# Halving the weight pieces and spreading their loads and stores over two DMA queues in an attention and feed-forward kernel

## The chip, the cores and the metric

The kernel runs on the 8 cores of one Trainium2 chip. Each core computes one of the 8 sequences of the batch, with all weights, and no core talks to another. The metric is the device time of the slowest core in microseconds. A core has five engines with an instruction stream each: TensorE (PE), VectorE (DVE), ScalarE (ACT), GpSimd (POOL) and SyncE (SP). In this kernel only SyncE and GpSimd issue DMAs. Each works through its stream in order, and a DMA that has a semaphore to wait for holds up what stands behind it in the same stream.

## What is computed

The reference, cut to what matters (x is 8 x 2048 x 2048, the feed-forward width is 8192):

```python
def quant_input(x):                       # rows to 8 bits, kept as floats
    s = 127.0 / clip(max(abs(x), axis=-1), 1e-5)
    return clip(round(x * s), -128, 127) / s

def weight_quant(w):                      # whole matrix to -1, 0, 1
    s = 1.0 / clip(mean(abs(w)), 1e-5)
    return clip(round(w * s), -1, 1) / s

xn   = layernorm(x)
qkv  = quant_input(xn) @ wqkv.T           # 16 query heads, 4 key/value heads, head size 128
q, k = rope(q), rope(k)
att  = softmax(causal(q k^T / sqrt(128))) v
s    = quant_input(rms(att) * norm_w) @ wo.T

h    = silu(quant(xn) @ weight_quant(w_gate).T) * (quant(xn) @ weight_quant(w_up).T)
g    = silu(quant(rms(h) * ln_weight) @ weight_quant(w_down).T)
out  = x + s * g
```

`weight_quant` needs the mean of the whole matrix before it can round an element, so each of the three feed-forward weights (64 MB each in float32) is read twice from HBM.

## The kernel before

One Python function, `build_program`, lays out the instructions of all engines by hand. `p.do(engine, ...)` appends an instruction to an engine's stream, and `p.dma(queue, dst, src, waits)` appends a DMA to SyncE's ("sync") or GpSimd's ("gpsimd"). What is appended first is issued first, and each entry carries the semaphore values that it waits for. VectorE and ScalarE also wait for their own instruction before.

The stages, in order:

- **Stage one** (L440 to L514): 16 tiles of 128 rows of x. VectorE takes sums, maxima and minima, normalizes and rounds; TensorE transposes, VectorE copies the result into `qxf`, which is also stored for the last stage.
- **QKV stage** (L563 to L634): 6 blocks of 512 columns by 16 row tiles, 16 matmuls each (L574), an eviction by VectorE (L590, or L583 for the values), six instructions for the rotation, and four transposes with copies.
- **Attention** (L664 to L831): 4 query blocks of 512 rows. In each, 16 heads: the query tile is loaded on SyncE (L672), scores are computed in groups of four key chunks (L678), ScalarE takes the exponential of a group (L686), VectorE masks the last one (L696), TensorE multiplies by the values (L706), VectorE scales (L714, L717). After the 16 heads come 4 row blocks (`for j`, L732) that are normalized, rounded and transposed by VectorE and TensorE, and then the output projection (L814) with its weight `woT` loaded on GpSimd.
- **Last stage** (L877 on): 4 quarters of 512 rows. Each has 16 blocks of 512 columns with gate (L906) and up (L914) matmuls, then the rounding of h (L955 to L1024), then the down projection (L1058) and the output. The gate and up weights of a block come in two halves of 1 MB each, all four on SyncE in the order gate half 0, up half 0, gate half 1, up half 1 (L888, L894). There is one buffer for gate and one for up: a gate half waits for the last gate matmul of the block before, an up half for the last up matmul.

The preparation of the three weights is woven into this. `phase_w_gen` (L337) is a Python generator that appends one piece of 128 x 2048 elements (`WP`, L335) and yields. Its first pass loads a piece (L346) and sums absolute values (L349) into one column of `wacc`; its second pass loads the piece again (L384), compares twice (L388, L392), combines (L395) and stores 512 KB of bfloat16 (L398). Both passes have two buffers for the loaded piece. `drive_w(n)` takes n steps of the generator. Before the change it is called once per head, after the head's instructions, with n = 7 (L727), and the 390 steps end in the last query block.

The first and the second pass take their buffers like this (first pass: the buffer is free after the reduction two pieces before; second pass: after L395 two pieces before, and the output buffer after the store two pieces before):

```python
tok_d = p.dma("sync", AF.ap(wb2 + (i % 2) * WP, WP), ..., waits=[use_tok[i % 2]] + ...)   # L384
... waits=[tok_d, tv3, out_tok[i % 2]]                                                    # L388
use_tok[i % 2] = tvq = p.do("vector", ...)                                                # L395
out_tok[i % 2] = p.dma("gpsimd", tdst[ch][...], AB.ap(too + ...), waits=[tvq])            # L398
```

Of the kernel before, what the change touches and what calls it, by code (L numbers as in the profile page):

```python
# [6 lines left out]
F32 = mybir.dt.float32  # L7
# [153 lines left out]
def build_program(debug=False, phases=5, p2_qbs=4, p3_qs=4):  # L161
    nc = bass.Bass("TRN2", target_bir_lowering=False)
# [58 lines left out]
    wsc = nc.alloc_sbuf_tensor("wsc", [128, 8], F32)  # L221
    wacc = nc.alloc_sbuf_tensor("wacc", [128, 64], F32)
    wtot = nc.alloc_sbuf_tensor("wtot", [128, 1], F32)
# [11 lines left out]
    p = Plan(nc)  # L235
# [98 lines left out]

    WP = 2048  # L335

    def phase_w_gen(wT, tern_d, nrows_chunks, wide, col_mc, col_s, done_sink):  # L337
# [6 lines left out]
        for i in range(npieces):  # L344
            ch, pc = divmod(i, npieces_per_chunk)
            tok_d = p.dma("sync", AF.ap(wb_off + (i % 2) * WP, WP),  # L346
                          wsrc[ch][:, pc * WP:(pc + 1) * WP],
                          waits=[red_tok[i % 2]] + (bar_w1 if i < 2 else []))
            red_tok[i % 2] = p.do("vector", lambda e, i=i: e.reduce_sum(  # L349
                wacc.ap()[:, i:i + 1], AF.ap(wb_off + (i % 2) * WP, WP),  # L350
                axis=AX.X, apply_absolute_value=True), waits=[tok_d], inc=True,
                drain=False)
            yield
# [28 lines left out]
        for i in range(npieces):  # L382
            ch, pc = divmod(i, npieces_per_chunk)
            tok_d = p.dma("sync", AF.ap(wb2 + (i % 2) * WP, WP),  # L384
                          wsrc[ch][:, pc * WP:(pc + 1) * WP],
# [11 lines left out]
                ALU.add, ALU.add), inc=True)  # L397
            out_tok[i % 2] = p.dma("gpsimd", tdst[ch][:, pc * WP:(pc + 1) * WP],  # L398
                                   AB.ap(too + (i % 2) * WP, WP), waits=[tvq])
# [15 lines left out]
    def drive_w(n):  # L415
        for _ in range(n):
            try:
                next(w_gen)
            except StopIteration:
                return  # L420
# [9 lines left out]
    if phases >= 1:  # L430
# [9 lines left out]
        for ti in range(NT):  # L440
# [62 lines left out]
            for j in range(NF):  # L503
# [7 lines left out]
                if j == NF - 1:  # L511
                    qxt_tok[ti % 2] = tv_e
                    qxf_done[ti] = tv_e
                    last_ev = tv_e  # L514
        tv_d = p.do("vector", lambda e: e.engine_nop(), waits=[last_ev], inc=True)
        qxf_store = p.dma("gpsimd", qxf_d.rearrange("(c p) n -> p c n", p=128),
# [23 lines left out]
    if phases >= 2:  # L540
        vtok_off = AB.take(NT * 516)
        wkb_off = AB.take(2 * NF * 512)
        qev_off = AF.take(2 * 512)
        ta_off = AF.take(256)
# [18 lines left out]
        for m, (sec, bi, c0) in enumerate(OBLK):  # L563
# [6 lines left out]
            for ti in range(NT):  # L570
                qi = ti % 4
                tm = None
                for f in range(NF):
# [5 lines left out]
                        inc=(f == NF - 1))  # L579
                st_last[m % 2] = tm  # L580
                axc = st_ax.ap()[:, ti:ti + 1]
                if sec == "v":
# [53 lines left out]
        AF.give(qev_off, 2 * 512); AF.give(ta_off, 256); AF.give(tb_off, 256)  # L636
        AF.give(xt_off, 2 * 2048); AF.give(y1_off, 2048)
        AB.give(rq_off, 2 * 512); AB.give(stage_off, 4 * 2048)
# [3 lines left out]
    if phases >= 3:  # L642
# [21 lines left out]
        for qb in range(p2_qbs):  # L664
            nch = 4 * (qb + 1)
            pv_done = []
            for h in range(NH):
# [34 lines left out]
                for j in range(4):  # L702
# [22 lines left out]
                    if h == NH - 1:  # L725
                        pv_done.append(tpv)
                drive_w(7)  # L727
            dbg2_tok = None
            if debug and qb == 0:
                dbg2_tok = p.dma("gpsimd", dbg2_d, AB.ap(ob_off, 8192), waits=pv_done)  # L730
            qof_done = []
            for j in range(4):  # L732
                jj = qb * 4 + j
                obj = AB.ap(ob_off + j * 2048, 2048)
# [110 lines left out]
    if phases >= 4:  # L845
# [31 lines left out]
        for Q in range(p3_qs):  # L877
# [6 lines left out]
            for ob in range(NF):  # L884
                tok_g = []
                tok_u = []
                for hf in range(2):
# [6 lines left out]
                    tok_u.append(p.dma(  # L894
                        "sync", AB.t.ap()[:, wu_off + hf * 8 * 512:wu_off + (hf + 1) * 8 * 512]
                        .rearrange("p (c n) -> p c n", n=512),
# [146 lines left out]
            for ob in range(4):  # L1043
                dmm_last = [None] * 4
                for sl in range(4):
                    buf = wg_off if sl % 2 == 0 else wu_off
                    tok_td = p.dma("sync",
                                   AB.t.ap()[:, buf:buf + NF * 512]
# [94 lines left out]
```

How the kernel before makes its waits and increments, by code:

```python
            def body(e):  # L120
                prev = 0
                for (fn, waits, tok, drain, incn) in self.ops[eng_name]:
                    for (sem, val) in waits:
                        e.wait_ge(sems[sem], val)
                    if chain and prev > 0:
                        e.wait_ge(sems[own], prev)
                    inst = fn(e)
                    if tok is not None:
                        if drain:
                            e.drain()
                            e.nop().then_inc(sems[tok[0]], incn)
                        else:
                            inst.then_inc(sems[tok[0]], incn)
                        if chain:
                            prev = tok[1]
                    elif drain:
                        e.drain()
```

## Time and profile before

| | us |
|---|---|
| median of 2 runs | 9967.63 (9966.02 to 9969.25) |
| the profiled execution | 9955.28 |
| span of its slowest core (core 3) | 9953.7 |
| spans of the 8 cores | 9809.7 to 9953.7 |
| TensorE matmuls, VectorE, ScalarE busy | 4687.3, 3609.8, 755.4 |

The profile is of one execution, on the slowest core. "Busy" leaves out waiting. In the lists of instructions the name before "<-" is the tile written, those behind it are read; "ab" and "af" are the two large on-chip arenas (bfloat16 and float32), "quad" is the PSUM, and tg, tu and td are the prepared weights in HBM. Times that begin a line are microseconds from the start of the span. No engine is busy for more than half of the span, so shares of busy time alone do not say what sets it.

### The profile page before, as it was taken

What the parts mean: (1) busy time and instruction counts of PE and PEld (TensorE: products, weight loads), DVE (VectorE), ACT (ScalarE), POOL (GpSimd) and SP (SyncE); (2) the same over time, 40 slices, a digit from 0 to 9 for tenths busy, and PEclk for the clock granted to TensorE, in tenths of its full rate; (3) what the DMA queues carried; (4) which work ended last, traced back from release to release, by engine and by line L of the source; (5) the groups of instructions that cost most, each with busy time, mean ns of one, the idle gap of its engine ahead of it and who ended that gap; (6) DMA issues with size and microseconds to landing.
All of it is one profiled execution on the core that took longest, in us unless ns stands there. A gap on an engine that the chain in (4) does not pass through costs nothing.

```text
span 9953.7 us, 64386 instructions; the slowest of 8 cores (9809.7 to 9953.7 us)
## 1 busy us (share of the span) xinstructions
PE 4687.3 (47%) x19950; PEld 2030.6 (20%) x19950; DVE 3609.8 (36%) x5307; ACT 755.4 (8%) x722; POOL 183.4 (2%) x274
## 2 busy tenths in 40 slices
PE   1144443103111322132347854788467883868637
PEld 0011111001010111111123321333123331323213
DVE  6733334674556354535430035000430006110260
ACT  1000000000000011101210010000100001000100
POOL 0000000000000000000000000000000000000000
PEclk9987776556555655565568776888677885878858
DMA  1110014674555454435414321433124330343304
GB/s 50 58 31 17 17 34 159 206 217 91 188 191 163 108 176 179 149 91 167 118 22 124 102 85 32 154 106 114 51 68 135 119 111 25 110 139 106 102 9 152
DMA packets 562082, 1064.07 MB, mean 107 GB/s; under 512 B 17619, under 2 KB 472275, under 8 KB 506323
## 3 DMA queue, kind: packets, MB, share of 16 engines
q1 hardware_dynamic: 478836, 866.48, 27.7%
q0 software_dynamic: 82912, 193.48, 7.1%
q8 instruction: 168, 2.75, 0.1%
q14 instruction: 166, 1.36, 0.0%
HBM read 963.94 MB, written 144.70 MB: 111 GB/s over the span
## 4 chain that ended last, share of the span: by engine, by line
PE 43%; DVE 24%; DMA 22%; issue 6%; ACT 4%; DVEq 1%; SPq 1%; ACTq 0%; POOL 0%; POOLq 0%
PE quad L914 9%; PE quad L1058 9%; PE quad L906 9%; DMA ab<-tg 6%; PE quad L574 5%; ACT ab L686 3%; DMA ab<-qf 3%; PE quad L678 3%; PE quad L814 2%; DVE ab L395 2%; DMA tg<-ab 2%; DVE wacc L349 2%; DMA ab<-woT 2%; DMA ab<-wqkvT 2%; DMA td<-ab 2%
## 5 line engine op out<-in xcount | busy, mean ns | idle before, releaser
L906 PE MATMUL quad<-ab 128*128 128x512 bf16 x4096 | 1117.7, 431 | 616.8 <-DMA ab<-tg 616.8
L678 PE MATMUL quad<-ab 128*128 128x512 bf16 x640 | 284.8, 595 | 1945.0 <-DMA ab<-qf 1718.6
L931 DVE SCALAR_TENSOR_TENSOR ab<-quad,c_au,ab 128x512 bf16<-128x512 f32 x256 | 192.2, 751 | 2296.1 <-PE quad L914 2296.1
L914 PE MATMUL quad<-ab 128*128 128x512 bf16 x4096 | 969.7, 392 | 0.0
L1058 PE MATMUL quad<-ab 128*128 128x512 bf16 x4096 | 922.1, 390 | 2.7 <-DVEq L1039 2.7
L906 PEld LDWEIGHTS quad<-ab 128*128 128x128 bf16 x4096 | 425.7, 106 | 1253.2 <-issue 910.1
L686 ACT ACTIVATE ab<-quad,s128bc 128x2048 bf16<-128x2048 f32 x160 | 314.8, 1967 | 3925.3 <-PE quad L678 3925.3
L574 PE MATMUL quad<-ab 128*128 128x512 bf16 x1536 | 472.8, 478 | 165.8 <-DMA ab<-wqkvT 165.8
L349 DVE TENSOR_REDUCE wacc<-af 128x1 f32<-128x2048 f32 x192 | 438.9, 2286 | 306.9 <-DMA af<-wgT 106.5
L914 PEld LDWEIGHTS quad<-ab 128*128 128x128 bf16 x4096 | 415.1, 101 | 534.3 <-issue 130.1
L1058 PEld LDWEIGHTS quad<-ab 128*128 128x128 bf16 x4096 | 409.2, 100 | 514.4 <-issue 109.9
L1021 PE MATMUL tra<-identb,ab 128*128 128x128 bf16 x512 | 135.6, 265 | 783.3 <-DVE ab L1012 683.4
L678 PEld LDWEIGHTS quad<-ab 128*128 128x128 bf16 x640 | 68.0, 123 | 2117.2 <-issue 2113.2
L395 DVE SCALAR_TENSOR_TENSOR ab<-ab 128x2048 bf16<-128x2048 bf16 x192 | 440.1, 2292 | 20.1
L1092 DVE TENSOR_TENSOR ab<-ab 128x2048 bf16<-128x2048 bf16 x16 | 19.6, 1225 | 1053.5 <-ACTq L131 927.5
L388 DVE TENSOR_SCALAR ab<-af,wsc 128x2048 bf16<-128x2048 f32 x192 | 247.1, 1287 | 319.3 <-DMA td<-ab 106.5
L926 ACT ACTIVATE ab<-quad,c_ag 128x512 bf16<-128x512 f32 x256 | 176.0, 687 | 2411.9 <-PE quad L906 2411.9
L814 PE MATMUL quad<-ab 128*128 128x512 bf16 x1024 | 272.9, 434 | 145.0 <-DMA ab<-woT 145.0
L706 PE MATMUL pva<-ab 128*128 128x129 bf16 x1280 | 150.5, 298 | 278.0 <-DVE ab L696 268.1
L574 PEld LDWEIGHTS quad<-ab 128*128 128x128 bf16 x1536 | 179.2, 119 | 424.8 <-issue 335.3
L696 DVE TENSOR_TENSOR ab<-ab,maskb 128x512 bf16<-128x512 bf16 x256 | 91.6, 420 | 465.7 <-ACTq L131 465.1
L392 DVE TENSOR_SCALAR ab<-af,wsc 128x2048 bf16<-128x2048 f32 x192 | 246.8, 1286 | 20.7
(174 smaller groups left out, 3448.4 us busy)
## 6 DMA issues: line engine op xcount, KB each, us to landing
af<-wgT SPq DMA_DIRECT2D x128, 1024.0 KB, 6.2
af<-wuT SPq DMA_DIRECT2D x128, 1024.0 KB, 5.9
af<-wdT SPq DMA_DIRECT2D x128, 1024.0 KB, 6.8
ab<-tg SPq DMA_DIRECT2D x128, 1024.0 KB, 8.4
ab<-tu SPq DMA_DIRECT2D x128, 1024.0 KB, 10.7
ab<-td SPq DMA_DIRECT2D x64, 2048.0 KB, 8.3
af<-x SPq DMA_DIRECT2D x32, 1024.0 KB, 6.2
tg<-ab POOLq DMA_DIRECT2D x64, 512.0 KB, 7.9
```

The lines of the kernel that those rows point to most:

```text
L349: red_tok[i % 2] = p.do("vector", lambda e, i=i: e.reduce_sum(wacc.ap()[:, i:i + 1], AF.ap(wb_off + (i % 2) * WP, WP), axis=AX.X, apply_ab ...
L388: p.do("vector", lambda e, i=i, sap=sap: e.tensor_scalar(AB.ap(t1o, WP), AF.ap(wb2 + (i % 2) * WP, WP), sap, 0.5, ALU.mult, ALU.is_ge), wa ...
L392: p.do("vector", lambda e, i=i, sap=sap: e.tensor_scalar(AB.ap(t2o, WP), AF.ap(wb2 + (i % 2) * WP, WP), sap, -0.5, ALU.mult, ALU.is_gt), i ...
L395: use_tok[i % 2] = tvq = p.do("vector", lambda e, i=i: e.scalar_tensor_tensor(AB.ap(too + (i % 2) * WP, WP), AB.ap(t1o, WP), -1.0, AB.ap(t ...
L574: tm = p.do("tensor", lambda e, f=f, ti=ti, m=m, qi=qi: e.matmul(quad_ap(qi), qxf_ap(f, ti * 128, 128), AB.ap(wkb_off + (m % 2) * NF * 512 ...
L678: tmm = p.do("tensor", lambda e, c=c, cc=cc, g=g, hh=hh: e.matmul(quad_ap(cc), AB.ap(kf_off + g * 2048 + c * 128, 128), AB.ap(qft_off + (h ...
L686: texp = p.do("scalar", lambda e, grp=grp: e.activation(AB.ap(probs_off + grp * 2048, 2048), quad.ap(), ACT.Exp, scale=s128bc.ap()), waits ...
L814: tmm = p.do("tensor", lambda e, f=f, j=j, ob=ob, qi=qi: e.matmul(quad_ap(qi), AB.ap(qof_off + j * 2048 + f * 128, 128), AB.ap(wo_off + f ...
L906: tg_mm = p.do("tensor", lambda e, f=f, ti=ti, gi=gi: e.matmul(quad_ap(gi), AB.ap(qxq_off + f * 512 + ti * 128, 128), AB.ap(wg_off + f * 5 ...
L914: tu_mm = p.do("tensor", lambda e, f=f, ti=ti, ui=ui: e.matmul(quad_ap(ui), AB.ap(qxq_off + f * 512 + ti * 128, 128), AB.ap(wu_off + f * 5 ...
L931: e.scalar_tensor_tensor(AB.ap(hq_off + ti * DI + ob * 512, 512), quad_ap(ui), st_au.ap()[:, tt:tt + 1], sg, ALU.mult, ALU.mult),
L1058: "tensor", lambda e, f=f, ti=ti, fg=fg, buf=buf: e.matmul(quad_ap(ti), AB.ap(hq_off + ti * DI + fg * 128, 128), AB.ap(buf + f * 512, 512) ...
```

## The change

Five edits; the rest of the kernel stays.

1. `WP` goes from 2048 to 1024: 128 pieces per pass and weight, each of half the size. `wacc` gets 128 columns.
2. In both passes the loads alternate between SyncE (even pieces) and GpSimd (odd pieces). The stores of the second pass alternate the other way round: GpSimd for even pieces, SyncE for odd ones.
3. The generator's steps are taken at more places: 2 after each tile of stage one, 1 after each group of 16 matmuls in the QKV stage (ahead of its eviction), 9 instead of 7 after each head, and 6 ahead of each row block of the output projection. For room, three buffers of stage one are given back ahead of the QKV stage instead of behind it.
4. The up weights are loaded on GpSimd instead of SyncE.
5. The odd slices of the down weight are loaded on GpSimd instead of SyncE.

```diff
-    wacc = nc.alloc_sbuf_tensor("wacc", [128, 64], F32)
+    wacc = nc.alloc_sbuf_tensor("wacc", [128, 128], F32)
-    WP = 2048
+    WP = 1024
@@ first pass
-            tok_d = p.dma("sync", AF.ap(wb_off + (i % 2) * WP, WP),
+            tok_d = p.dma(("sync", "gpsimd")[i % 2], AF.ap(wb_off + (i % 2) * WP, WP),
                           wsrc[ch][:, pc * WP:(pc + 1) * WP],
                           waits=[red_tok[i % 2]] + (bar_w1 if i < 2 else []))
@@ second pass
-            tok_d = p.dma("sync", AF.ap(wb2 + (i % 2) * WP, WP),
+            tok_d = p.dma(("sync", "gpsimd")[i % 2], AF.ap(wb2 + (i % 2) * WP, WP),
                           wsrc[ch][:, pc * WP:(pc + 1) * WP],
                           waits=[use_tok[i % 2]] + ((bar_w2 + [tv3]) if i < 2 else []))
...
-            out_tok[i % 2] = p.dma("gpsimd", tdst[ch][:, pc * WP:(pc + 1) * WP],
+            out_tok[i % 2] = p.dma(("gpsimd", "sync")[i % 2], tdst[ch][:, pc * WP:(pc + 1) * WP],
                                    AB.ap(too + (i % 2) * WP, WP), waits=[tvq])
@@ stage one, after each of 16 tiles
+            drive_w(2)
@@ ahead of the QKV stage
+        AF.give(xt_off, 2 * 2048); AF.give(y1_off, 2048)
@@ QKV stage, after each of 96 groups of 16 matmuls
                 st_last[m % 2] = tm
+                drive_w(1)
@@ attention, after each head
-                drive_w(7)
+                drive_w(9)
@@ attention, row blocks of the output projection
             for j in range(4):
+                drive_w(6)
@@ last stage, up weights
                     tok_u.append(p.dma(
-                        "sync", AB.t.ap()[:, wu_off + hf * 8 * 512:wu_off + (hf + 1) * 8 * 512]
+                        "gpsimd", AB.t.ap()[:, wu_off + hf * 8 * 512:wu_off + (hf + 1) * 8 * 512]
@@ last stage, down weights
-                    tok_td = p.dma("sync",
+                    tok_td = p.dma(("sync", "gpsimd")[sl % 2],
```

## Rows read from the trace of the kernel before

**Rows 1.** Busy us by stage (instructions), TensorE clock, DMA share, GB/s: stage one, attention.
```profile
0.00:475.00 475.00, 76.34 (x290) 33.80 (x290) 324.26 (x652) 45.44 (x73) 1.96 (x7) 1.00 0.14 42
...
1550.60:5251.70 3701.10, 888.79 (x4492) 442.41 (x4492) 1877.65 (x2110) 353.28 (x224) 161.50 (x240) 0.56 0.49 150
```

**Rows 2.** Chain of waits, first pass: start us, length us, what.
```profile
1570.57 6.14 DMA af<-wgT
```

**Rows 3.** Timeline of the second pass: start, busy us, engine, instruction [idle <-releaser].
```profile
1973.78 0.46 SPq L111 DMA_DIRECT2D ab<-qf  x1
...
2022.08 2.29 DVE L395 SCALAR_TENSOR_TENSOR ab<-ab 128x2048 bf16<-128x2048 bf16 x1
2024.50 0.33 SPq L111 DMA_DIRECT2D af<-wgT  x1
2024.96 0.53 POOL L111 DMA_DIRECT2D tg<-ab  x1 [6.61 <-DVE ab L395]
2024.97 0.73 SPq L111 DMA_DIRECT2D ab<-qf  x1
2027.07 1.29 DVE L388 TENSOR_SCALAR ab<-af,wsc 128x2048 bf16<-128x2048 f32 x1 [2.71 <-DMA tg<-ab]
...
2034.52 1.86 PE L678 MATMUL quad<-ab 128*128 128x512 bf16 x4 [42.54 <-DMA ab<-qf]
...
2039.56 1.43 DVE L696 TENSOR_TENSOR ab<-ab,maskb 128x512 bf16<-128x512 bf16 x4
...
2045.09 1.29 DVE L388 TENSOR_SCALAR ab<-af,wsc 128x2048 bf16<-128x2048 f32 x1
```

**Rows 4.** Waits of SyncE's queue, 1990 to 2090: us in total, times, longest.
```profile
SPq L124 <- DVE ab L395: 90.0, 13, 10.5
```

**Rows 5.** Groups of instructions by line: busy us, mean ns | idle before, releaser.
```profile
L395 DVE SCALAR_TENSOR_TENSOR ab<-ab 128x2048 bf16<-128x2048 bf16 x192 | 440.1, 2292 | 20.1
L349 DVE TENSOR_REDUCE wacc<-af 128x1 f32<-128x2048 f32 x192 | 438.9, 2286 | 306.9 <-DMA af<-wgT 106.5 <-DMA af<-wdT 99.4 <-DMA af<-wuT 95.1
...
L388 DVE TENSOR_SCALAR ab<-af,wsc 128x2048 bf16<-128x2048 f32 x192 | 247.1, 1287 | 319.3 <-DMA td<-ab 106.5 <-DMA tu<-ab 98.6 <-DMA tg<-ab 86.4
...
L1005 DVE TENSOR_SCALAR af<-ab,h_sp 128x4096 f32<-128x4096 bf16 x32 | 75.3, 2353 | 5.6 <-DVEq L131 3.8
...
L590 DVE TENSOR_SCALAR af<-quad,c_ax 128x512 f32<-128x512 f32 x80 | 60.1, 751 | 511.8 <-PE quad L574 511.8
```

**Rows 6.** DMA issues in 5000:5010 and in 4870:4880: count, KB, us to landing.
```profile
ab<-qf SPq DMA_DIRECT2D x1, 128.0 KB, 2.1
...
td<-ab POOLq DMA_DIRECT2D x1, 512.0 KB, 2.9
```

**Rows 7.** DMA issues of the whole span: count, KB, median us to landing.
```profile
af<-x SPq DMA_DIRECT2D x32, 1024.0 KB, 6.2
...
ab<-woT POOLq DMA_DIRECT2D x32, 1024.0 KB, 12.5
```

**Rows 8.** Chain of waits, a head without weight pieces: two groups of scores.
```profile
4877.48 1.88 PE quad L678 x4
...
4881.68 1.88 PE quad L678 x4
```

**Rows 9.** Timeline of the last stage, from one block of 512 columns to the next.
```profile
5294.47 0.36 SPq L111 DMA_DIRECT2D ab<-tg  x1
...
5297.93 0.36 SPq L111 DMA_DIRECT2D ab<-tu  x1
...
5298.38 0.53 SPq L111 DMA_DIRECT2D ab<-tg  x1
...
5300.58 2.90 PE L906 MATMUL quad<-ab 128*128 128x512 bf16 x8 [2.79 <-DMA ab<-tg]
5307.71 3.57 PE L906 MATMUL quad<-ab 128*128 128x512 bf16 x8 [4.23 <-DMA ab<-tg]
5311.07 3.85 PE L914 MATMUL quad<-ab 128*128 128x512 bf16 x16
```

More of the change, by code:

```diff
@@ L636, in build_program @@
         AF.give(qev_off, 2 * 512); AF.give(ta_off, 256); AF.give(tb_off, 256)
-        AF.give(xt_off, 2 * 2048); AF.give(y1_off, 2048)
         AB.give(rq_off, 2 * 512); AB.give(stage_off, 4 * 2048)
```

## The prediction

> **What bounds the kernel now.** I read the span in the table, 9953.7 us, and then the busy time by stage. The middle stage, attention with the output projection and nearly all of the weight preparation, is 3701 us long, and in it TensorE is busy for 889 us and VectorE for 1878 us [rows 1]. Neither engine fills it, so some order of waits sets its length, and the next views look for that order.
>
> The chain of waits shows what the first pass over a weight (the sum of absolute values) waits for: a load of 1 MB lands 6.14 us after its issue, the reduction takes 2.29 us [rows 2, 5], and only then is the next load into that buffer issued. With two buffers a piece costs (6.14+2.29)/2 = 4.2 us.
>
> The timeline of the second pass (the ternary weights) shows the other pattern [rows 3]. VectorE finishes a piece with L395 at 2024.37. SyncE issues the next-but-one load 0.13 us later, GpSimd issues the store 0.59 us after that end, and VectorE goes on at 2027.07 with a piece already loaded. The head's query tile is issued at 2024.97, while three pieces are still to be computed; its scores start 9.5 us later, at 2034.52, and its mask starts at 2039.56, the moment VectorE is free. So queries, scores and exponentials lie behind weight pieces. From one query issue to the next it is 2024.97-1973.78 = 51.2 us. Mask to first piece is 2045.09-2039.56 = 5.5 us; the seven pieces take the other 45.7, 6.5 each. What the reader should keep from this: **loads and stores sit on different queues, so a load never stands behind a store.** SyncE does block at waits in its order: 90.0 us of a 100 us window, all on L395 [rows 4]. GpSimd's store starts after its L395 likewise.
>
> **The change part by part.**
>
> *The order of the queues in the second pass.* Piece i loads on SyncE if i is even and on GpSimd if odd; its store goes to the other queue. So the store of piece i-1 and the load of piece i are on the same queue, in that order. The store waits for the last VectorE instruction of piece i-1. The load of piece i, whose buffer came free one piece earlier, cannot be issued before it. Load and computation no longer overlap, but follow each other. Only the first piece after a stretch of other VectorE work (a head, or a projection row block) is loaded beneath that work.
>
> Compute of a 1024-wide piece: from 2048 to 4096 columns L388's kind of instruction grows from 1287 (L388) to 2353 ns (L1005), 0.52 ns a column; L349 and L395 run at half that speed, 1.04 ns a column by the same rows doubled [rows 5]. Hence L388 and L392 0.75 us each, L395 1.22 us, L349 1.22 us. With 0.1 us between instructions a second-pass piece is 2.95 us, a first-pass piece 1.33 us.
>
> Landing of 512 KB: no row has such a load alone. A 128 KB load alone took 2.1 us [rows 6] and a 1 MB load 6.2 us [rows 7]; the straight line between them gives 3.9. The 256 KB store just ahead in the same queue adds something: 512 KB stored alone took 2.9 us [rows 6], so I take 0.8 for half of it, 4.7 in all. Bounds: 2.9, as if a load cost what that store did, and 6.1, as if half the bytes saved nothing.
>
> Cycle of a second-pass piece: on SyncE 0.13 + 0.45 (the store's issue) + 4.7 + 0.1 + 2.95 = 8.3 us; on GpSimd 0.6 + 0.6 + 5.0 (0.3 for its slower issue, my choice) + 0.1 + 2.95 = 9.25. Mean 8.8 per 1024 columns, against 6.5 per 2048 before.
>
> A rule of the Trainium skill bears on the same length. Its page "DMA: Bandwidth & Descriptors", section "Anatomy of one DMA — SWDGE (gpsimd) path", gives 2.0 us plus the bytes over 436 GB/s, so 3.2 us for 512 KB; as an estimate by that page the cycle would be about 0.7 us shorter and the whole kernel some 240 us faster than my sum, still far slower than before. The 2.9 us store fits that rule, and the 6.2 us load, for which it gives 4.4, does not.
>
> *First-pass pieces.* A load here waits only for the reduction two pieces earlier, so two stay in flight. Cycle per pair: 0.13 + 4.2 + 0.05 + 1.33 = 5.7 on SyncE, about 6.5 on GpSimd; 3.1 us a piece, 6.2 per 2048 columns against 4.2.
>
> *Where the pieces go.* There are 128 pieces per pass and weight, 774 steps in all with the six steps between passes. Stage one takes 16x2 and the QKV stage 96x1: together exactly the first pass of the gate weight. Attention then runs 9 steps per head and 6 per row block of the projection. Counting them off: second-pass pieces stand 360 in heads (40 heads' worth) and 24 in row blocks (4 of them); first-pass pieces 208 in heads (23.1) and 48 in row blocks (8). All ends in the last head.
>
> *Sum for attention.* Before: 192 pieces, 27.4 heads per pass. Second pass 27.4x45.7 = 1254 us. First pass, two pieces of each seven loaded beneath the head: 27.4x(2x2.4+5x4.2) = 708. Together 1962 us go.
> After: second pass 40x(2.95+8x8.8) = 2934, row blocks 4x(2.95+5x8.8) = 188; first pass 23.1x(2x1.33+7x3.1) = 564, row blocks 8x(2x1.33+4x3.1) = 121. Together 3807 us come.
>
> *The query behind the pieces.* It is issued after the previous head's last SyncE operation. If that is a store (last piece odd), it waits for all VectorE work of that head: 3.2 us to issue and land, then 4.2 per group of four key blocks, the distance of two score groups in the chain [rows 8], all uncovered. If it is the load of an even piece, about 8.3 us of load and compute cover it. Uncovered ahead of the mask at the first query block: 7.4 and 2.2 us, 4.8 on average, against 0 before. At the last (four groups) 20.0 and 14.9, 17.5 on average, against 9.5+16.8-14.6 = 11.7 before, so 5.8 more. I take 5.5 for 40 heads: +220 us.
>
> *Stage one and QKV.* In stage one VectorE is busy 324 of 475 us and sets the pace [rows 1]; 32 reductions of 1.33 are all on the path, +42 us, and the first weight load waits for everything of tile 0 with the second x load queued behind it, +8: +50. In the QKV stage VectorE idles 511.8 us before the 80 evictions of L590 [rows 5], 6.4 us each, which takes the 1.33 us reduction put ahead of each; its load was issued two tiles earlier. 0 us; were that cover gone, 96x1.33 = 128 us.
>
> *Up-projection loads on GpSimd.* Before, the order on SyncE is gate half 0, up half 0, gate half 1. Up half 0 waits for the last up matmuls; so gate half 1 leaves at 5298.38 instead of 5294.8 though its buffer was free, and TensorE waits 2.79 us for half 0 and then 4.23 us for half 1 [rows 9]. After, both gate halves leave together. Half 0's wait stays; half 1's can shrink by 4.2 at best. But the up halves leave no earlier than at 5298 and flow beside half 1; by the woT row (GpSimd, 12.5 us, twice the bytes at its source) [rows 7] they would land at 5308 to 5311, and TensorE reached the up matmuls at 5311.07 before. I take 2 us for each of 64 blocks: -130 us; bounds -270 (all of 4.2) and +60 (half 1 delayed by 1).
> The down-projection loads land under matmuls of the slice before, both queues alike: 0.
>
> *Sum:* -1962 + 3807 + 220 + 50 - 130 = +1985. On the profiled execution's 9955.3 us this gives 11,940; the median of the runs is 12.3 above it, so about 11,955.
>
> **The rivals.**
> A. *Serial order as above*, 11,955; landing between 4.2 and 5.6 gives 11,750 to 12,300. For it: both queues block at a wait in rows 3 and 4.
> B. *Short landing:* 512 KB behind a store lands in 3.2 us or less. With 340 exposed second-pass pieces, 1.5 us or more off each is -510 and more: about 11,400. For it speak the 2.9 us store and the higher rates (a burst has few bytes to move); against it the 6.2 us of 1 MB.
> C. *Long landing:* 6.1 us as for twice the bytes, or GpSimd's queue is slow to deliver loads: +1.4x340 = +480, about 12,430. For it: GpSimd's loads of woT take 12.5 us.
> D. *Not slower: the loads run ahead of the blocked stores,* if an issuing engine did not hold a ready load behind a waiting store. Then a pair of pieces takes one store's landing and a compute, about (4+0.6+2.95)/2 = 3.75 us a piece, second pass 384x3.75 = 1440 against 1254, first pass 685 against 708, stage one +50, last stage -130: +85 us, 10,050, within 2%. It decides wherever the exposed landing falls below about 0.5 us a piece. Against it stands all of rows 4.
> E. *The last stage gains far more,* its whole 7 us of waits per block: -450 instead of -130, giving 11,630 with A's attention. The Trainium skill's page "DMA: Bandwidth & Descriptors", section "Issuing engines are not separate DMA queues", speaks against it: only the time of issuing is saved by a second engine. Rows 9 show that what would be saved here is a wait in the order of issue, half of the 7 us.
>
> **How the numbers follow.** A 0.70, B 0.12, C 0.10, E 0.03, D 0.05. The likeliest gives 11,955. The range must leave out D and the far tails of B and C: 11,400 to 12,500. About 2% is what a measurement of this kernel can tell from no change. Slower by over 2%: A, B, C and E, 0.94, as 2% is 200 us and the smallest of these adds over 1400. Within 2%: 0.04. Faster by over 2%: 0.02, D with a last stage that gains what E says.
>
> **What would show it.** In the profile after: in the second pass VectorE idles 5 to 6 us before nearly every L388, and its releaser is the weight's load, not the store as before; pieces start 8 to 9 us apart; the heads there are 84 us apart at the first query block and about 100 at the last; the attention stage is near 5800 us; TensorE waits some 2 us less per block of the last stage. I would be wrong if L388's idle time is under 2 us with a store as its releaser (D), and in size if the L388 cycle is under 7.5 or over 10 us.

## The result and the profile after

| | before | after |
|---|---|---|
| median, all runs | 9917.51 us (10 runs) | 11688.80 us (11 runs) |
| ratio | | 1.1782, 95% interval 1.1753 to 1.1811 |
| span of the profiled core | 9953.7 us | 11687.3 us |

The changed kernel is 17.8% slower. The forecast was 11,955 us in a range of 11,400 to 12,500. The "before" of the table is lower than the 9967.63 us that the forecast started from: that was the median of two runs, this is that of ten. The tables of stages add up to the difference of the two profiled spans, +1733.6 us. This is the busy time by stage of the kernel after (stretch, length, PE, PEld, DVE, ACT and POOL busy with their instructions, TensorE clock, DMA share, GB/s), for stage one, the QKV stage, attention and the last stage; [rows 1] has two of the four for before, and the last line here is the last stage of the kernel before:

```profile
0.00:520.00 520.00, 74.87 (x285) 33.26 (x285) 359.12 (x674) 45.45 (x73) 9.88 (x22) 1.00 0.21 71
520.00:1632.70 1112.70, 537.36 (x1862) 204.15 (x1861) 476.61 (x1004) 0.00 (x0) 37.51 (x60) 0.78 0.29 74
1632.70:7192.00 5559.30, 905.95 (x4492) 443.35 (x4492) 1866.62 (x2750) 353.28 (x224) 310.05 (x560) 0.54 0.31 88
7192.00:11687.30 4495.30, 3086.02 (x13312) 1321.59 (x13312) 1053.27 (x1648) 356.60 (x425) 158.10 (x176) 0.82 0.31 101
...
5251.70:9953.70 4702.00, 3199.75 (x13312) 1353.64 (x13312) 1052.93 (x1648) 356.66 (x425) 8.53 (x16) 0.78 0.31 97
```

The first two stages together take 1632.7 us instead of 1550.6 (+82), attention 5559 instead of 3701 (+1858), the last stage 4495 instead of 4702 (-207). VectorE is busy in attention for 1867 us, as before (1878): the added time is idle time. The DMA share in attention falls from 0.49 to 0.31, so the DMA engines aren't full either.

The timeline of the kernel after in the second pass, four pieces in a row (start, busy us, engine, instruction, idle time before it and what ended that):

```profile
1893.54 0.75 DVE L388 TENSOR_SCALAR ab<-af,wsc 128x1024 bf16<-128x1024 f32 x1
1894.40 0.75 DVE L392 TENSOR_SCALAR ab<-af,wsc 128x1024 bf16<-128x1024 f32 x1
1895.26 1.23 DVE L395 SCALAR_TENSOR_TENSOR ab<-ab 128x1024 bf16<-128x1024 bf16 x1
1897.10 0.55 POOL L111 DMA_DIRECT2D tg<-ab  x1 [25.27 <-DVE ab L395]
1897.64 0.53 POOL L111 DMA_DIRECT2D af<-wgT  x1
1902.28 0.75 DVE L388 TENSOR_SCALAR ab<-af,wsc 128x1024 bf16<-128x1024 f32 x1 [5.80 <-DMA af<-wgT]
1903.14 0.75 DVE L392 TENSOR_SCALAR ab<-af,wsc 128x1024 bf16<-128x1024 f32 x1
1904.00 1.23 DVE L395 SCALAR_TENSOR_TENSOR ab<-ab 128x1024 bf16<-128x1024 bf16 x1
1905.36 0.32 SPq L111 DMA_DIRECT2D tg<-ab  x1
1905.77 0.38 SPq L111 DMA_DIRECT2D af<-wgT  x1
1909.94 0.75 DVE L388 TENSOR_SCALAR ab<-af,wsc 128x1024 bf16<-128x1024 f32 x1 [4.72 <-DMA af<-wgT]
...
1918.71 0.75 DVE L388 TENSOR_SCALAR ab<-af,wsc 128x1024 bf16<-128x1024 f32 x1 [5.83 <-DMA af<-wgT]
```

This is the whole effect in twelve lines. L395 of a piece ends at 1896.49. GpSimd then stores that piece and, in the next slot, loads the next one; it had sat idle for 25 us with that load behind the store. The buffer of that load had come free 18.7 us before the load went out, at 1878.95, with the end of L395 two pieces earlier. VectorE idles 5.80 us until the load lands. Then the same on SyncE. In [rows 3] the load at 2024.50 was issued while VectorE still had pieces in hand, and what ended the wait was a store; now it is the load at every piece. Pieces of half the size start 8.74, 7.66 and 8.77 us apart.

Over the whole kernel the group of L388 (busy us, mean ns, idle before and what ended it) has 1866 us of idle time ahead of it, against 319 in [rows 5]; below it L349, and the wait of the scores for the query tile:

```profile
L388 DVE TENSOR_SCALAR ab<-af,wsc 128x1024 bf16<-128x1024 f32 x384 | 289.2, 753 | 1865.6 <-DMA af<-wdT 653.8 <-DMA af<-wuT 604.8 <-DMA af<-wgT 601.7
...
L349 DVE TENSOR_REDUCE wacc<-af 128x1 f32<-128x1024 f32 x384 | 468.5, 1220 | 441.2 <-DMA af<-wdT 206.0 <-DMA af<-wuT 201.7 <-DMA af<-wgT 9.1
...
L680 PE MATMUL quad<-ab 128*128 128x512 bf16 x640 | 296.1, 615 | 3483.1 <-DMA ab<-qf 3256.7 <-ACTq L131 225.2 <-DVE ab L826 1.1
```

TensorE's wait for the query tile grew by as much (3256.7 us, 1718.6 before), but it is a consequence: the query is queued behind the weight pieces, and they are what VectorE is short of. L388's 1546 us of added idle time are 83% of attention's growth.

### The profile page after: what moved, and what is told of

Read it like the earlier page. It is cut to its first block, busy times and chain, and to the rows that moved or that the text cites. A ratio compares the mean times of both kernels' runs of the same rounds, so it can differ in the third digit from the quotient of the medians.

```text
span 11687.3 us, 67869 instructions; the slowest of 8 cores (11597.4 to 11687.3 us)
## 1 busy us (share of the span) xinstructions
PE 4604.2 (39%) x19950; PEld 2002.4 (17%) x19950; DVE 3755.6 (32%) x6075; ACT 755.3 (6%) x722; POOL 515.5 (4%) x818
## 4 chain that ended last, share of the span: by engine, by line
PE 34%; DMA 27%; DVE 25%; issue 7%; ACT 3%; POOL 1%; DVEq 1%; SPq 1%; ACTq 0%; POOLq 0%
PE quad L1061 8%; PE quad L917 7%; PE quad L909 6%; DMA af<-wdT 6%; DMA af<-wuT 5%; DMA ab<-tu 5%; PE quad L576 4%; DMA af<-wgT 4%; DVE ab L395 4%; ACT ab L688 3%; PE quad L680 3%; DVE ab L388 2%; DVE ab L392 2%; DMA ab<-qf 2%; PE quad L817 2%
## 5 line engine op out<-in xcount | busy, mean ns | idle before, releaser
L680 PE MATMUL quad<-ab 128*128 128x512 bf16 x640 | 296.1, 615 | 3483.1 <-DMA ab<-qf 3256.7
L909 PE MATMUL quad<-ab 128*128 128x512 bf16 x4096 | 1023.3, 406 | 441.3 <-DMA ab<-tg 440.9
L917 PE MATMUL quad<-ab 128*128 128x512 bf16 x4096 | 940.1, 381 | 84.5 <-DMA ab<-tu 84.5
L1061 PE MATMUL quad<-ab 128*128 128x512 bf16 x4096 | 922.4, 390 | 2.7 <-DVEq L1042 2.7
L388 DVE TENSOR_SCALAR ab<-af,wsc 128x1024 bf16<-128x1024 f32 x384 | 289.2, 753 | 1865.6 <-DMA af<-wdT 653.8
L680 PEld LDWEIGHTS quad<-ab 128*128 128x128 bf16 x640 | 69.3, 126 | 3666.6 <-issue 3665.9
L349 DVE TENSOR_REDUCE wacc<-af 128x1 f32<-128x1024 f32 x384 | 468.5, 1220 | 441.2 <-DMA af<-wdT 206.0
L909 PEld LDWEIGHTS quad<-ab 128*128 128x128 bf16 x4096 | 412.9, 103 | 1017.0 <-issue 604.0
L576 PE MATMUL quad<-ab 128*128 128x512 bf16 x1536 | 486.2, 488 | 184.5 <-DMA ab<-wqkvT 184.5
L917 PEld LDWEIGHTS quad<-ab 128*128 128x128 bf16 x4096 | 395.9, 98 | 597.3 <-issue 142.2
L1061 PEld LDWEIGHTS quad<-ab 128*128 128x128 bf16 x4096 | 409.2, 100 | 514.6 <-issue 110.2
L395 DVE SCALAR_TENSOR_TENSOR ab<-ab 128x1024 bf16<-128x1024 bf16 x384 | 470.6, 1226 | 40.1
L1024 PE MATMUL tra<-identb,ab 128*128 128x128 bf16 x512 | 135.7, 265 | 786.9 <-DVE ab L1015 686.7
L817 PE MATMUL quad<-ab 128*128 128x512 bf16 x1024 | 277.6, 439 | 134.3 <-DMA ab<-woT 134.3
L787 PE MATMUL tra<-identb,ab 128*128 128x128 bf16 x128 | 33.9, 265 | 739.6 <-DVE ab L781 711.3
L392 DVE TENSOR_SCALAR ab<-af,wsc 128x1024 bf16<-128x1024 f32 x384 | 289.1, 753 | 41.2
L576 PEld LDWEIGHTS quad<-ab 128*128 128x128 bf16 x1536 | 182.1, 121 | 453.9 <-issue 391.7
```

The costliest lines, as they stand in the source:

```text
L388: p.do("vector", lambda e, i=i, sap=sap: e.tensor_scalar(AB.ap(t1o, WP), AF.ap(wb2 + (i % 2) * WP, WP), sap, 0.5, ALU.mult, ALU.is_ge), wa ...
L392: p.do("vector", lambda e, i=i, sap=sap: e.tensor_scalar(AB.ap(t2o, WP), AF.ap(wb2 + (i % 2) * WP, WP), sap, -0.5, ALU.mult, ALU.is_gt), i ...
L395: use_tok[i % 2] = tvq = p.do("vector", lambda e, i=i: e.scalar_tensor_tensor(AB.ap(too + (i % 2) * WP, WP), AB.ap(t1o, WP), -1.0, AB.ap(t ...
L576: tm = p.do("tensor", lambda e, f=f, ti=ti, m=m, qi=qi: e.matmul(quad_ap(qi), qxf_ap(f, ti * 128, 128), AB.ap(wkb_off + (m % 2) * NF * 512 ...
L680: tmm = p.do("tensor", lambda e, c=c, cc=cc, g=g, hh=hh: e.matmul(quad_ap(cc), AB.ap(kf_off + g * 2048 + c * 128, 128), AB.ap(qft_off + (h ...
L817: tmm = p.do("tensor", lambda e, f=f, j=j, ob=ob, qi=qi: e.matmul(quad_ap(qi), AB.ap(qof_off + j * 2048 + f * 128, 128), AB.ap(wo_off + f ...
```

## The experiments

Each experiment's ratio is against runs of the kernel before on the same chip and in the same rounds.

### The store on the queue of its own load

From the changed kernel:

```diff
-            out_tok[i % 2] = p.dma(("gpsimd", "sync")[i % 2], tdst[ch][:, pc * WP:(pc + 1) * WP],
+            out_tok[i % 2] = p.dma(("sync", "gpsimd")[i % 2], tdst[ch][:, pc * WP:(pc + 1) * WP],
```

> The changed kernel with one edit: the store of a second-pass piece goes to the queue that loaded this piece (even pieces SyncE, odd pieces GpSimd), so that no load stands behind the store of the piece before it. Theory 'order' (loads and computing follow each other because load i stands behind store i-1 on the same queue): after a store of piece i, the same queue issues the load of piece i+2, whose buffer is free at that very moment, so two loads overlap one computation: a piece takes (0.5 + 4.1 + 0.1 + 2.95 + 0.5)/2 = 4.1 us instead of the 8.2 us between L388 starts of the changed kernel. 340 pieces of the second pass were exposed: 340 x 4.1 = 1390 us less, about 10,300 us; L388's idle time before it falls from 1866 us to about 500. Rival 'size and path' (halved pieces and GpSimd's loads are slow by themselves): as many DMAs, of the same sizes, on the same two queues, so within 2% of the changed kernel, 11,500 to 11,900 us.

Measured: 10349.57 us, ratio 1.0453 (1.0409 to 1.0498), that is 1339 us less than the changed kernel for a swap of two words. The group of L388 and its timeline in this run:

```profile
L388 DVE TENSOR_SCALAR ab<-af,wsc 128x1024 bf16<-128x1024 f32 x384 | 289.2, 753 | 524.4 <-DMA af<-wdT 184.0 <-DMA af<-wuT 161.7 <-DMA af<-wgT 161.3
```

```profile
2008.12 0.75 DVE L388 TENSOR_SCALAR ab<-af,wsc 128x1024 bf16<-128x1024 f32 x1 [1.78 <-DMA af<-wgT]
...
2009.84 1.23 DVE L395 SCALAR_TENSOR_TENSOR ab<-ab 128x1024 bf16<-128x1024 bf16 x1
2011.20 0.32 SPq L111 DMA_DIRECT2D tg<-ab  x1
2011.62 0.46 SPq L111 DMA_DIRECT2D af<-wgT  x1
2012.49 0.75 DVE L388 TENSOR_SCALAR ab<-af,wsc 128x1024 bf16<-128x1024 f32 x1 [1.42 <-DMA af<-wgT]
```

The load at 2011.62 stands behind a store as before, but it is the load of the piece after next: VectorE starts the next piece 0.87 us later, with data that the other queue had fetched. Idle time ahead of L388 is 1341 us less. That this is the gain to within 2 us is partly chance: attention is 1311 us shorter in the profiled executions (4248 against 5559 us), the other 28 are in the other stages. The result is 50 us above the 10,300 expected, and the rival (within 2% of the changed kernel) fell. The two kernels issue the same DMAs of the same sizes, as many on each queue, so neither size nor the GpSimd path explains those 1339 us: the order does.

### The alternation alone, put into the kernel before

From the kernel before, in the second pass only:

```diff
-            tok_d = p.dma("sync", AF.ap(wb2 + (i % 2) * WP, WP),
+            tok_d = p.dma(("sync", "gpsimd")[i % 2], AF.ap(wb2 + (i % 2) * WP, WP),
...
-            out_tok[i % 2] = p.dma("gpsimd", tdst[ch][:, pc * WP:(pc + 1) * WP],
+            out_tok[i % 2] = p.dma(("gpsimd", "sync")[i % 2], tdst[ch][:, pc * WP:(pc + 1) * WP],
```

> The kernel before with one part of the change: in the second pass alone, loads alternate between SyncE and GpSimd and stores the other way round, with 2048-wide pieces and all else as before. Theory 'order': a piece takes 0.5 + 6.2 (load of 1 MB) + 0.5 for the store ahead of it + 0.1 + 5.0 = 12.3 us where it is exposed, six of seven per head; a head's seven pieces take 5.0 + 6 x 12.3 = 79 us instead of 45.7, times 27.4 heads = +910, and the later query +150: about 10,980 us, a ratio near 1.107. Rival 'size': pieces are not halved, so no more than 1% of change, 9,820 to 10,020 us.

Measured: 11001.69 us, ratio 1.1111 (1.1083 to 1.1140), where 1.107 was expected. Pieces are whole here, and the loss is there: L388's idle time is 1195 us, ended by loads, and pieces start 13.1, 11.6 and 12.7 us apart:

```profile
L388 DVE TENSOR_SCALAR ab<-af,wsc 128x2048 bf16<-128x2048 f32 x192 | 246.9, 1286 | 1194.5 <-DMA af<-wgT 406.0 <-DMA af<-wuT 399.9 <-DMA af<-wdT 386.0
```

```profile
2007.98 1.29 DVE L388 TENSOR_SCALAR ab<-af,wsc 128x2048 bf16<-128x2048 f32 x1 [8.61 <-DMA af<-wgT]
...
2021.11 1.29 DVE L388 TENSOR_SCALAR ab<-af,wsc 128x2048 bf16<-128x2048 f32 x1 [8.05 <-DMA af<-wgT]
...
2032.67 1.29 DVE L388 TENSOR_SCALAR ab<-af,wsc 128x2048 bf16<-128x2048 f32 x1 [6.49 <-DMA af<-wgT]
...
2045.39 1.29 DVE L388 TENSOR_SCALAR ab<-af,wsc 128x2048 bf16<-128x2048 f32 x1 [7.65 <-DMA af<-wgT]
```

So the crossed order can be taken out of the changed kernel and put into the one before, and the loss goes and comes with it. One control is missing: the kernel before with alternating loads and each store on its load's queue, whole pieces. How much of these 1105 us is the crossing, and how much the alternation by itself, this run doesn't tell.

### The up weights on GpSimd, alone

From the kernel before:

```diff
                     tok_u.append(p.dma(
-                        "sync", AB.t.ap()[:, wu_off + hf * 8 * 512:wu_off + (hf + 1) * 8 * 512]
+                        "gpsimd", AB.t.ap()[:, wu_off + hf * 8 * 512:wu_off + (hf + 1) * 8 * 512]
```

> The kernel before with only the up weights' loads moved from SyncE to GpSimd. The last stage was 207 us shorter in the changed kernel. Theory: this edit alone gives it, 9,700 to 9,720 us on a median of 9,917 (ratio 0.979), and TensorE's wait for the gate weights falls from 617 us to about 440. Rival (the odd down slices on GpSimd or the different clock after a long slow stage give it): under 50 us, 9,870 us or more.

Measured: 9727.99 us, ratio 0.9824 (0.9798 to 0.9849), 169 us less, where 197 to 217 were expected. The last stage alone takes 4473 us of the profiled span (4702 before, 4495 after). Attention is as long as before here (3699 us), so a clock changed by a longer stage ahead isn't the reason. The wait for gate weights falls to 427 us (about 440 expected), and 104 us of waits for up weights appear:

```profile
L906 PE MATMUL quad<-ab 128*128 128x512 bf16 x4016 | 1023.6, 408 | 432.8 <-DMA ab<-tg 426.8 <-issue 1.8
L914 PE MATMUL quad<-ab 128*128 128x512 bf16 x4012 | 929.1, 379 | 107.7 <-DMA ab<-tu 103.5
```

The edit gives the gain of the last stage. The odd down slices on GpSimd were not run alone; the three kernels that have both edits take 4464, 4470 and 4495 us for this stage and this one 4473, so nothing of a size that single executions would show is left for them.

### The same loads in another order, on one queue

From the kernel before:

```diff
                 for hf in range(2):
                     tok_g.append(p.dma(
                         "sync", AB.t.ap()[:, wg_off + hf * 8 * 512:wg_off + (hf + 1) * 8 * 512]
...
+                for hf in range(2):
                     tok_u.append(p.dma(
                         "sync", AB.t.ap()[:, wu_off + hf * 8 * 512:wu_off + (hf + 1) * 8 * 512]
```

> The kernel before with the four half loads of a block issued in another order, gate 0, gate 1, up 0, up 1, all on SyncE as before. Theory 'order of issue': the gain of the second queue is that gate half 1 no longer stands behind up half 0, so this order on one queue gives as much: 9,700 to 9,720 us. Rival 'a queue of its own': the transfers of two queues flow side by side and that gives the gain, so one queue gives nothing: 9,870 to 9,960 us. The Trainium skill (page 'DMA: Bandwidth & Descriptors', section 'Issuing engines are not separate DMA queues') says that a second issuing engine saves only the time of issuing, which is on the first theory's side.

Measured: 9677.92 us, ratio 0.9779 (0.9748 to 0.9810), 219 us less, as much as the second queue gave, or a little more (the intervals overlap by 0.0012 at their ends). The same place as in [rows 9], in this run:

```profile
5290.68 0.98 SPq L111 DMA_DIRECT2D ab<-tg  x2
...
5294.14 2.67 SPq L111 DMA_DIRECT2D ab<-tu  x2
...
5296.95 1.89 PE L907 MATMUL quad<-ab 128*128 128x512 bf16 x8 [2.96 <-DMA ab<-tg]
5299.85 1.89 PE L907 MATMUL quad<-ab 128*128 128x512 bf16 x8 [1.01 <-DMA ab<-tg]
5302.97 1.89 PE L915 MATMUL quad<-ab 128*128 128x512 bf16 x8 [1.23 <-DMA ab<-tu]
5305.77 1.89 PE L915 MATMUL quad<-ab 128*128 128x512 bf16 x8 [0.92 <-DMA ab<-tu]
```

Both gate halves leave at 5290.7. The wait for the second falls from 4.23 to 1.01 us, and 1.23 and 0.92 us appear ahead of the up halves, which TensorE had not waited for. The waits for gate halves that are left are of another kind: in both kernels the core's DMA engines are fully busy in them, at 336 to 363 GB/s. The gain was one of order and needed no second queue. The Trainium skill, page "DMA: Bandwidth & Descriptors", section "Issuing engines are not separate DMA queues", says that a second issuing engine saves only the time of issuing; this pair of runs agrees, 9677.92 us on one queue against 9727.99 on two.

### Half-sized pieces alone

From the kernel before: `WP = 1024`, `wacc` with 128 columns, `drive_w(14)` for `drive_w(7)`.

> The kernel before with pieces of 1024 columns and twice the generator steps per head (14 for 7), loads on SyncE and stores on GpSimd as before, nothing else. Theory 'order' leaves a rest: the changed kernel with its stores on their own queue is still 4.5% slower than before, and halving should explain it, since two buffers of half the size keep half the bytes in flight. From the 4.1 to 4.6 us that 512 KB took to land: first pass (0.13+4.1+0.1+1.33)/2 = 2.8 us a piece, 27.4 heads x (2x1.33+12x2.8) = 994 us against 708; second pass (0.13+4.3+0.1+2.95)/2 = 3.75 us, 27.4 x (2x3.05+12x3.75) = 1400 against 1254: +430, about 10,330 us, ratio 1.043. Rival (halving is free, the rest comes from the earlier generator steps or from GpSimd's loads): within 1%, 9,800 to 10,000 us.

Measured: 10544.15 us, ratio 1.0651 (1.0614 to 1.0688), +637 us, more than the 430 expected; the rival (halving is free) fell. By VectorE's groups the first pass takes 1034 us (994 expected, 746 before) and the second 1597 (1400 expected, 1294 before). In the second it isn't the load that VectorE waits for, but the store:

```profile
L388 DVE TENSOR_SCALAR ab<-af,wsc 128x1024 bf16<-128x1024 f32 x384 | 289.7, 754 | 466.9 <-DMA td<-ab 157.6 <-DMA tg<-ab 146.8 <-DMA tu<-ab 140.0
```

```profile
tg<-ab POOLq DMA_DIRECT2D x128, 256.0 KB, 4.7
```

A 256 KB store lands in 4.7 us here. A load of 512 KB has gone out on SyncE a moment before it, at the end of the same L395 (0.13 us after it against GpSimd's 0.6). In the changed kernel, where the store goes out ahead of the load, it takes 2.3 to 2.4 us. With two store buffers a pair of pieces takes 4.7 for the landing, 0.6 from L395 to the issue and 2.95 of compute, 8.25 us in all: 4.1 us a piece, against the 3.75 expected. I had left the store out of the sum.

### The generator's steps put back

From the kernel with the store on the queue of its load: `drive_w` of stage one, of the QKV stage and of the row blocks taken out, `drive_w(14)` per head for `drive_w(9)`.

> The changed kernel with stores on the queue of their own load, and the generator steps put back to where they were before (14 per head, none in stage one, in the QKV stage or ahead of row blocks). It differs from the run with stores on their own queue by the place of the steps alone. Theory 'the moved steps help': 128 first-pass pieces of 2.7 us come back into heads (+346 us) and stages one and two get back the 82 us that they had grown by: +260, about 10,610 us. Rival 'the moved steps cost what they save' (row blocks and stage one are paced by VectorE as the heads are): within 1%, 10,250 to 10,450 us.

Measured: 10677.17 us, ratio 1.0776 (1.0736 to 1.0817), 328 us slower than with the moved steps, where 260 were expected (the kernel before had medians of 9907.55 and 9896.55 us in the two sets of runs). So moving the steps helps by 328 us: attention is 406 us shorter (4248 against 4654 us) and the first two stages 72 us longer. This run also differs from the one with half-sized pieces by the alternation and the last stage's loads alone. Its attention is 4654 us against 4361 in the profiled executions: alternating the loads costs 293 us even with each store on its load's queue. Nearly all of it shows ahead of VectorE's instructions: L388 has 574.5 us of idle time against 466.9, L349 624.5 against 565.4, the mask 669 against 545, together 291. And what ends L388's idle time are loads again, not stores:

```profile
L388 DVE TENSOR_SCALAR ab<-af,wsc 128x1024 bf16<-128x1024 f32 x384 | 289.4, 754 | 574.5 <-DMA af<-wdT 205.8 <-DMA af<-wuT 176.1 <-DMA af<-wgT 175.8
```

### Four buffers, and two

From the kernel before, with the gate, gate, up, up order. `NB` is 4 in one version and 2 in the other:

```diff
-    WP = 2048
+    WP = 1024
+    NB = 4
...
-        wb2 = AF.take(2 * WP)
+        wb2 = AF.take(NB * WP)
...
-        too = AB.take(2 * WP)
+        too = AB.take(NB * WP)
...
                 st_last[m % 2] = tm
+                drive_w(1)
...
-                drive_w(7)
+                drive_w(11)
```

and `i % NB` for `i % 2` at every buffer and token; `wacc` has 128 columns and the three buffers of stage one are given back early, as in the changed kernel. Loads stay on SyncE, stores on GpSimd.

> A version meant to be faster than both: the kernel before with gate, gate, up, up as the order of loads on SyncE, pieces of 1024 columns in four load buffers and four store buffers (the same room as two of 2048), loads on SyncE, stores on GpSimd, one generator step after each group of 16 matmuls in the QKV stage, 11 per head. Theory: with no load behind a store and four loads in flight, VectorE sets the pace of the second pass, 384 x 3.05 = 1171 us; the first pass has 288 pieces left in heads, 4 of 11 beneath other work at 1.33 us, the others at 2.1 us, the rate of 250 GB/s seen before: 526 us; together 1700 against 1962. With the order of loads (-219): -480, +20 in the QKV stage: about 9,440 us, ratio 0.953. Rival (the bytes, not the number in flight, set the pace): only the order of loads and the QKV stage's share gain, 9,600 us or more.

> The version with four buffers, with two instead, all else the same. It tells what half-sized pieces cost when only two are in flight. Theory: first pass 2.8 us a piece, second 3.75 us where exposed: per head of 11 pieces 9 exposed, so second pass 384 x (2x3.05+9x3.75)/11 = 1390, first pass 288 x (2x1.33+9x2.8)/11 = 730; 420 more than with four buffers, about 9,860 us. Rival (the number of buffers does not matter at equal piece size): within 1% of the four-buffer run.

Measured: 9353.68 us with four, ratio 0.9451 (0.9418 to 0.9485); 10094.40 us with two, ratio 1.0193 (1.0159 to 1.0226). The first is 86 us faster than expected, the second 234 us slower. The number of buffers is worth 741 us, where 420 were expected; the version with two was sized too low for the reason of the half-sized pieces, the store. The group of the first comparison with four and with two buffers (L389 in these versions is L388 of before):

```profile
L389 DVE TENSOR_SCALAR ab<-af,wsc 128x1024 bf16<-128x1024 f32 x384 | 289.2, 753 | 54.4 <-DMA af<-wuT 4.6 <-DMA af<-wdT 4.5 <-DMA af<-wgT 4.4
```

```profile
L389 DVE TENSOR_SCALAR ab<-af,wsc 128x1024 bf16<-128x1024 f32 x384 | 290.0, 755 | 474.8 <-DMA td<-ab 154.1 <-DMA tg<-ab 148.1 <-DMA tu<-ab 147.0
```

With four, VectorE waits for next to nothing in the second pass. A 256 KB store takes longer to land than in any other run (5.2 us), and no one waits for it. The second pass gains 420 us of idle time this way. The first pass, which has loads and no stores, gains 285:

```profile
L350 DVE TENSOR_REDUCE wacc<-af 128x1 f32<-128x1024 f32 x384 | 468.5, 1220 | 215.4 <-DMA af<-wdT 64.9 <-DMA af<-wuT 61.3 <-DMA af<-wgT 57.1
```

```profile
L350 DVE TENSOR_REDUCE wacc<-af 128x1 f32<-128x1024 f32 x384 | 468.4, 1220 | 500.7 <-DMA af<-wdT 209.0 <-DMA af<-wuT 185.3 <-DMA af<-wgT 88.0
```

So more load buffers help by themselves; what the store buffers give apart from them in the second pass wasn't run. The version with four takes 5.5% less time than the kernel before and 20% less than the changed one, with pieces of the changed kernel's size. Some 219 us of its 554 are the order of the gate and up loads.

## Why the prediction was right, and where it was off

**The mechanism and its place were right.** The prediction named a load that cannot be issued before the store of the piece ahead of it, L388's idle time passing from a store to a load, pieces 8 to 9 us apart (8.2 on average over two), and a loss that is nearly all in attention. The first two experiments show it from both sides. Rival D (loads run ahead of blocked stores) fell: the load at 1897.64 had its buffer free for 18.7 us and went out only behind the store. Rivals B and C would have had landings of 3.2 or 6.1 us; measured were 3.8 to 4.6. Rival E fell too: the last stage gained 207 us, not 450, and some 525 us of waits for weights are left in it.

**The sum, term by term** (from the idle and busy times of VectorE's groups in attention, gaps between instructions included):

| term | forecast | measured |
|---|---|---|
| second pass, after | 3122 | 1866 idle + 1130 = 2996 |
| first pass in attention, after | 685 | 312 busy + 418 idle = 730 |
| both passes, before | -1962 | -(1294 + 746) = -2040 |
| the later query | +220 | idle ahead of the mask 648 - 466 = +183 |
| attention in all | +2065 | +1858 (the terms give 1869) |
| first two stages | +50 | +82 |
| last stage | -130 | -207 |
| all | +1985 | +1734 |

The forecast of 11,955 us is 266 above the measured median. Of these, 50 are the starting value, 9967.63 us from two runs where ten gave 9917.51. On medians the change costs 1771 us; the profiled execution of before was 38 us above its median, so the table ends at 1734.

**The landing was 0.5 us too long.** From its own issue, a 512 KB load lands after 3.8 to 3.9 us on SyncE and 4.4 on GpSimd in the timeline shown. I had 4.7 and 5.0: 3.9 from the straight line and 0.8 for the store ahead in the queue. The line was right for these loads, and the store ahead, which went out 0.4 us earlier, cost nothing visible: where SyncE's loads have no store ahead, in the run with half-sized pieces alone, their medians are 4.2 to 4.4 us. In these rows the cycle is 8.2 us instead of 8.8, and the heads at the first query block were 79.4 us apart instead of 84. It didn't stay so: in the second pass of the down weight the same loads land after 4.6 us on both queues. Over all three weights the second pass is 126 us shorter than forecast, 0.4 us for each of the 340 exposed pieces. Why the landing grows towards the end wasn't tested. The Trainium skill's fit (page "DMA: Bandwidth & Descriptors", section "Anatomy of one DMA — SWDGE (gpsimd) path") gives 3.2 us for this size and was 1.2 us short of GpSimd's loads here (0.6 to 0.7 of SyncE's, for which the page doesn't give it), so the measurement decides for the line through this kernel's own rows.

**"Before" was worth more.** I took 1962 us out for the old passes from one head and one chain; the groups say 2040. An instruction group's busy and idle time over the whole stage would have been the better source.

**Two slips that change little.** When the query goes out at 2024.97, two pieces are still to be computed ahead of its mask, at 2027.07 and 2034.38, not three. And the uncovered times of the query, 2.2 and 14.9 us, are 7.4 and 20.0 less some 5.2, not less the 8.3 us of cover that the sentence names; with 8.3 the term would have come out near 160 us, below the 183 measured instead of above.

**The last stage gained 207 instead of 130 us.** The step (half 1's wait can shrink, but the up halves land at 5308 to 5311, about when TensorE wants them) had the direction right. Its size was a choice of 2 us per block; the profile after has 441 us of waits for gate and 84 for up, against 617 for gate alone, 91 us less. The rest, some 115 us, is in the matmuls themselves: PE is busy 3086 us there and not 3200, at a granted clock of 0.82 and not 0.78. In [rows 9] the eight matmuls after the 4.23 us wait take 3.57 us, at a granted clock of 0.50; after the 1.01 us wait of the reordered kernel they take 1.89, at 1.00. These are the clock's two levels, 1.2 and 2.4 GHz. Fewer matmuls run at the lower one, which I hadn't counted. One execution's clock moves too: other runs that leave the last stage as it was take 4626 and 4658 us for it instead of 4702, so a part of the 207 is the profiled execution of before. The up loads alone gained 169 us on medians, and that is the better measure of this term.

**The first stages grew by 82, not 50.** Stage one grew by 51.5, as worked out: the first load of the QKV weights goes out at 527.13 instead of 475.62. (The table of stages cuts at 520, ahead of the last two reductions.) The QKV stage was forecast at 0 and grew by 30.5: the cover for the reduction held (L349 has 23 us of idle time in all 128), but the wait for the QKV weights rose from 165.8 to 184.5 us and the matmuls were busy 13 us longer. The step "its load was issued two tiles earlier", which gave 0, looked at VectorE alone and not at what else was loading: the DMA share of this stage rises from 0.15 to 0.29. That the pieces' loads hold the QKV weights up is likely by this, but wasn't tested.

**Five parts, one sum.** By these runs the changed kernel is made of: half-sized pieces +637, loads and stores alternating +293 even in the harmless order, the crossed order +1339, earlier steps -328, up loads on GpSimd -169. Together +1772; measured +1771. This proves less than it seems to. Half-sized pieces, the steps put back, the store on its load's queue and the changed kernel form a chain in which each kernel is compared with its neighbour, so these differences add up whatever they are. Only one link is taken from elsewhere: from half-sized pieces to the steps put back it is 133 us on medians, and 293 - 169 = 124 stand for it. Taken in another order the parts could have other sizes. Two of the five edits help, the earlier steps and the up loads on GpSimd, and the second could be had by reordering alone.

**What stays open.** Why harmless alternation costs 293 us in attention was not tested. GpSimd issues later after VectorE (0.6 us after L395 against 0.13), the store now goes out ahead of the load on the same queue, and the query's place in SyncE's order is another; how much each takes wasn't separated.

## What to carry to other kernels

Write down, for each issuing engine, the order of its DMAs with what each waits for: a load that can go should never stand behind a store that must wait for work done later than the load's own buffer came free. Alternating two queues crosswise (load here, store there) with two buffers puts exactly the wrong store ahead of each load; with the store on its load's queue the same wait is one the load has anyway. Even so the alternation was not free here: loads all on one queue and stores all on the other took 293 us less in attention. Before halving a tile, count what is in flight: half the size wanted twice the load buffers here, and where VectorE waits for a store, as it did with two, look at the store buffers as well.

## What the runs showed of the hardware

- **A store's landing goes with what was issued around it.** A 256 KB store landed in 2.3 to 2.4 us in the changed kernel, where it goes out ahead of the load; from GpSimd it took 4.5 to 4.8 us when SyncE had issued a 512 KB load half a microsecond earlier, and 5.2 us with four load buffers. With each store on its load's queue, GpSimd's took 2.3 to 2.4 us and SyncE's 3.1 to 3.6. A 512 KB store took 2.9 to 3.6 us in the run with alternation alone and 7.9 to 8.6 us in the kernel before. A landing read in a profile is one in its company and can't be carried over to another order. That the load is the cause is read from these rows and wasn't tested by itself.
- **Landing against size in loads** (medians, pieces of the feed-forward weights in float32): 512 KB 3.8 to 4.7 us with two buffers and 4.9 to 5.6 with four, 1 MB 5.6 to 6.8. A 128 KB query load alone took 2.1. Size isn't all: 1 MB loads of the prepared weights took 8.0 to 10.9 us and those of woT 11.5 to 14.5. GpSimd's loads of pieces landed between 0.5 us sooner and 0.7 us later than SyncE's of the same size, its 2 MB loads of the down weight 1.2 to 1.6 us later.
